# Nine warm-up products instead of five ahead of the first weight products

## The diff under test

The second warm-up set (PH:1), between the one-column bias products and the first two-column weight products, issues nine products instead of five. Nothing is moved, and no wait is changed. The five that were there stay, and `warmed` is signalled after the ninth.

```diff
--- before.py
+++ after.py
@@ -71,7 +71,7 @@
     return sum(len(leaves(i)[1]) for i in range(k + 1)) - 1
 
 
-WARM_UP = (12, 5, 4, 4, 4, 4)
+WARM_UP = (12, 9, 4, 4, 4, 4)
 
 
 class Signal:
```

## The program it belongs to

```python
h = jnp.maximum(_layernorm(x, axis=-1), 0.0)
x = x + L0(h, adj)      # 8-head attention, below
h = ...; x = x + L1(h, adj)   # one-head attention
h = ...; x = x + L2(h, adj)   # sum over neighbours, two-layer MLP
h = ...; x = x + L3(h, adj)   # five gated steps (GRU) over the graph

# L0
feat_proj = (feats @ fc_w + fc_b).reshape(bs, n, HEADS, dim).transpose(0, 2, 1, 3)
q = feat_proj @ q_w + q_b
k = feat_proj @ k_w + k_b
logits = q + jnp.swapaxes(k, -1, -2)
masked = leaky_relu(logits + (1.0 - adj) * NEG)
attn = softmax(masked)
out = (attn @ feat_proj) ... @ fp_w + fp_b + feats
return sigmoid(out)
```

## Baseline

| what | value |
|---|---|
| time before, median of 3 runs | 245.68 us (245.06 to 245.79) |
| the profiled execution's own time | 246.31 us |
| its span, slowest core (cores 1, 5 and 7: 244.5, 244.0, 244.5) | 244.5 us |
| spans of cores 0, 2, 3, 4, 6 | 244.2, 240.7, 243.3, 242.3, 242.6 us |
| mean granted clock, cores 0 to 7 | 0.982, 0.981, 0.997, 0.988, 0.988, 0.982, 0.988, 0.983 |
| TensorE (PE) busy on core 1 | 234.5 us, 96% of the span |
| VectorE, ScalarE, GpSimd busy on core 1 | 204.3, 192.6, 131.6 us |
| chain that ended last | PE 80%, DVE 6%, DMA 5%, POOL 3% |

### Its profile

One profiled execution on the slowest core, in us unless ns is written; L12 is line 12 of the kernel. 1 busy time (PEld: TensorE's weight loads), 2 busy tenths in 40 slices (PEclk: granted clock), 3 DMA queues, 4 the chain that ended last, 5 costly groups with the idle time before them and its releaser, 6 DMA issues.

```text
span 244.5 us, 5335 instructions; the slowest of 8 cores (240.7 to 244.5 us)
## 1 busy us (share of the span) xinstructions
PE 234.5 (96%) x1617; PEld 156.2 (64%) x1617; DVE 204.3 (84%) x503; ACT 192.6 (79%) x532; POOL 131.6 (54%) x155
## 2 busy tenths in 40 slices
PE   7999999999999999999999999889989999999991
PEld 2776567786886779878788685555434545555570
DVE  3256999999999999997998879768968889798995
ACT  3529999999999999999997694978946657566861
POOL 5323976699939596139544457362235354351361
PEclk9869999999999999999999999999999999999997
DMA  5998000000000000000001001060122132100014
GB/s 148 243 243 245 19 1 3 0 4 1 0 4 0 3 1 0 3 1 3 1 3 43 0 4 43 0 46 0 44 67 66 43 86 46 43 4 0 0 47 130
DMA packets 23534, 10.01 MB, mean 41 GB/s; under 512 B 13393, under 2 KB 22865, under 8 KB 23506
## 3 DMA queue, kind: packets, MB, share of 16 engines
q1 hardware_dynamic: 21378, 8.62, 15.1%
q10 hardware_dynamic: 2128, 1.05, 1.4%
HBM read 5.47 MB, written 1.05 MB: 27 GB/s over the span
## 4 chain that ended last, share of the span: by engine, by line
PE 80%; DVE 6%; DMA 5%; POOL 3%; issue 2%; ACT 2%; SPq 0%; DVEq 0%; POOLq 0%; ACTq 0%
PE banks L523 13%; PE banks L524 13%; PE banks L525 13%; PE banks L663 12%; PE banks L652 6%; DMA nat<-hs_lo 3%; PE banks L777 3%; PE banks L629 3%; PE banks L631 3%; PE banks L737 2%; PE banks L600 2%; PE banks L716 2%; PE banks L535 1%; PE banks L591 1%; DMA xw<-in_x 1%
## 5 line engine op out<-in xcount | busy, mean ns | idle before, releaser
L932 ACT ACTIVATE prob<-prob,negmax 128x128 f32<-128x128 f32 x128 | 49.4, 395 | 0.0
L1209 POOL TENSOR_TENSOR hs_lo<-hs,hs_hi 128x512 f16<-128x512 f32 x20 | 23.2, 1163 | 41.9 <-DVE hs_hi L1525 23.5
L1160 POOL TENSOR_TENSOR prob<-prob,rowinv 128x512 f32<-128x512 f32 x23 | 24.4, 1077 | 17.1 <-DVE rowinv L1358 17.1
L663 PEld LDWEIGHTS banks<-u_t,probT 128*128 128x128 f32 x256 | 30.1, 192 | 2.0 <-ACT prob L925 0.5
L663 PE MATMUL banks<-u_t,probT 128*128 128x128 f32 x256 | 31.3, 276 | 0.0
L932 ACT ACTIVATION_READ_ACCUMULATOR prob<-prob,negmax 128x1 f32 x128 | 24.9, 195 | 0.0
L523 PE MATMUL banks<-agg_hi_t,wih_hi 128*128 128x512 f16 (+1 forms) x63 | 23.2, 369 | 0.3 <-DVE agg_lo_t L1455 0.2
L523 PE MATMUL banks<-hs_hi,whh_hi 128*128 128x512 f16 (+1 forms) x63 | 23.2, 369 | 0.1
L524 PE MATMUL banks<-hs_lo,whh_hi 128*128 128x512 f16 (+1 forms) x63 | 23.2, 369 | 0.0
L525 PE MATMUL banks<-agg_hi_t,wih_lo 128*128 128x512 f16 (+1 forms) x63 | 23.2, 369 | 0.0
L525 PE MATMUL banks<-hs_hi,whh_lo 128*128 128x512 f16 (+1 forms) x63 | 23.2, 369 | 0.0
(11 more groups left out here) (211 smaller groups left out, 645.0 us busy)
## 6 DMA issues: line engine op xcount, KB each, us to landing
xw<-in_x SPq DMA_DIRECT2D x4, 256.0 KB, 6.7
adj_in<-in_adj SPq DMA_DIRECT2D x4, 256.0 KB, 7.0
out<-xw ACTq DMA_DIRECT2D x3, 256.0 KB, 2.6
weight_sb<-in_weight SPq DMA_DIRECT2D x1, 589.5 KB, 7.6
fc_sb<-in_fc SPq DMA_DIRECT2D x2, 256.0 KB, 5.5
fc_sb<-in_fc SPq DMA_DIRECT2D x1, 512.0 KB, 7.1
gru_sb<-in_gru SPq DMA_DIRECT2D x1, 512.0 KB, 9.7
out<-xw ACTq DMA_DIRECT2D x2, 128.0 KB, 2.3
```

What stands on the lines that cost most here:

```text
L663: last = mm(bank_of(st)[:, 0:D], probT[:, b % RPT, cols(h)], u_t[:, b % RU, cols(h)], start=(h == 0), stop=(h == HEADS - 1))
L932: a.activation(prob[:, b % RP, cols(h)], prob[:, b % RP, cols(h)], ACT.Exp, bias=negmax[:, b % RP, h:h + 1], accum_out=rowsum[:, b % RP, h ...
L1160: p.tensor_tensor(four(prob[:, b % RP, c]), four(prob[:, b % RP, c]), rowinv[:, b % RP, 4 * half:4 * half + 4].unsqueeze(2) .broadcast_to( ...
L1209: p.tensor_tensor(hs_lo[:, g, :], hs[:, g, :], hs_hi[:, g, :], ALU.subtract)\
```

## Timing with the edit

New time over old: 0.9956, so close to no change.

The kernel after takes 245.04 us (median of 20 executions, 243.72 to 247.02) against 245.93 us before (20 executions, 245.06 to 247.22): ratio 0.9956, 95% interval 0.9939 to 0.9974. By the ratio it is faster by 0.44%, about 1.1 us; the two medians lie 0.9 us apart. The forecast was a gain of 2 us, to 243.7 us.

The account below looks back on a forecast made before the run. The slowest core, core 1 with its clock at 0.50 over 12 to 16 us, was taken to set the time. Clock gain 3.3 less 0.6 gives 2.7 us, discounted to 2 us: 243.7 us, range 241.9 to 246.2 us.

Parts of the forecast that it names:

- The price: TensorE between 7 and 10 us: four added products cost 0.87 us, about 0.6 us on core 1's path, nothing on core 7's.
- The clock as the gain on one core: Core 1, 12 to 16 us: keeping the clock instead of 0.50 brings 3.3 us, less 0.6, a gain of 2.7 us.
- From one core to the slowest of eight: Whole kernel: the slowest core sets the time, so about half to three quarters of core 1's gain is taken, 2 us.
- the start of the sum: Time of the kernel before from which the gain was subtracted: 245.68 us, the median of 3 executions.
- the discount: Early stretch: one of eight cores may still fall, later and for a shorter while, so 2.7 us becomes 2 us.

Follow-up runs that it names:

- after, again: The kernel after the change (nine warm-ups), unchanged, run once more for more executions and a second trace: 246.06 us, ratio 0.9972 to the kernel before.

## Review

### Why the prediction missed the size

**What made the kernel faster.** On most of the cores whose TensorE clock would fall early, the four added products keep it at 2.4 GHz. In the profiled executions core 1 was granted 0.50 over 12 to 16 us before and 1.00 after, started the second weight products at 15.09 instead of 17.60 us, and ended at 241.7 instead of 244.5 us. The kernel's time, which is that of the slowest core, gained only 0.9 us by the medians (245.93 to 245.04 us) and 1.1 us by the ratio (0.9956, interval 0.9939 to 0.9974). Two things ate the rest: cores that kept the clock but waited longer for the DMA transposes of the last layer's state, and the few cores whose clock still fell. With TensorE's wait for those transposes taken away from both kernels, on another chip, no core's clock fell with nine warm-ups, and nine against five were worth 2.46 us: 241.87 against 244.33 us.

**The price: right in the product, near in what lands.** The prediction gave the four products 0.87 us, of which about 0.6 us would land on core 1's path. The group grew from 1.25 to 2.12 us, which is 0.87. Core 1's transposes started 0.67 us later, but 0.20 us of that is that the whole set began later in that execution (7.98 against 7.78 us). So the four products put 0.47 us on the path; that 0.67 comes near the forecast 0.6 is partly luck.

**The clock as the gain on one core: right.** The prediction gave core 1 a net gain of 2.7 us, 3.3 for the clock less 0.6. The trace shows 2.5 us at the second weight products (17.60 less 15.09), or 2.7 us with the later start of the set taken out, and 2.8 us in the span. That the wide products do it, and not the delay, was shown apart: with the four products replaced by four of two columns, the delay was nearly the same (0.81 us) and TensorE was busy throughout, the clock still fell to 0.50, and the time was the kernel before's (ratio 1.0002, 0.9969 to 1.0036).

**From one core to the slowest of eight: wrong.** This is the step that failed. The prediction discounted the 2.7 us to 2 us for a core that might still fall, and had no term for what else could make a core the slowest. It put at nothing the spread of the cores that keep their clock. A core's mean clock over its span tells the two kinds apart in most cases: 0.9915 or more where it held, under 0.9855 where it fell for long. Before the change the slowest core of every one of 21 executions on one chip had a mean under 0.9855. Fallen cores of that kind ended at a median of 244.4 us, and cores that had kept the clock at 241.8 us, so what the latter suffered later didn't matter. After the change the slowest core had 0.9915 or more in 12 of 20 executions on the first chip and in 6 of 10 on the second (there one stood at 0.992, where the kind is open). The median core on the first chip ended at 241.6 us, but the slowest of eight at 243.25 us. A small part of the miss is the start of the sum: it used 245.68 us, the median of 3 executions, where 20 give 245.93 us.

**What spreads the cores that keep their clock: above all the transposes.** In the profile after the change the last core to end, core 6 at 242.0 us, was the first to start the second weight products (14.13 us). Core 2 started them at 14.17 us and ended at 240.4 us. The waits of TensorE for the transposes (total, times, longest) of core 1 before the change, and of cores 2 and 6 after it:

```profile
PE banks L777 <- DMA nat<-hs_lo: 2.1, 2, 1.1
...
PE banks L777 <- DMA nat<-hs_lo: 1.4, 2, 1.2
...
PE banks L777 <- DMA nat<-hs_lo: 2.5, 2, 1.3
```

In a profile with thirteen warm-ups, the slowest of its seven executions, two cores that were level at 16 us ended 2.2 us apart (245.3 and 243.1 us); in the stretch from 180 us on, TensorE had waited 3.0 us for transposes on one and 0.9 us on the other. A core's span comes close to the start of its second weight products, plus its waits for the transposes, plus 225 us. In the five traces that have these waits the sum lies within 0.4 us of the span on 37 of 40 cores; the other three end 0.8 to 1.0 us later than it says, one of them with the clock fallen at 181 us. Some of them:

| kernel, core | second weight products | waits for transposes | sum with 225 | span |
|---|---|---|---|---|
| before, 1 | 17.60 | 2.1 | 244.7 | 244.5 |
| before, 2 | 14.26 | 1.7 | 241.0 | 240.7 |
| after, 1 | 15.09 | 1.8 | 241.9 | 241.7 |
| after, 2 | 14.17 | 1.4 | 240.6 | 240.4 |
| after, 6 | 14.13 | 2.5 | 241.6 | 242.0 |
| after, again, 5 (early fall) | 16.74 | 2.4 | 244.1 | 244.0 |
| thirteen, 1 | 15.99 | 4.3 | 245.3 | 245.3 |

The profile before showed 1.4 to 2.1 us of these waits on its eight cores, a narrow band. It said nothing of the 2.5 to 4.3 us seen on some cores in later ones. The start spreads the cores too: 14.13 to 15.13 us in the profile after the change. Without the wait, nine warm-ups gave times within 0.7 us (241.67 to 242.36), where 20 executions of the kernel after range over 3.3 us.

**The cores that still fall: a part of up to half, not settled.** Early falls did not vanish: one trace shows a core that waited 0.30 us for the fc weights, was granted 0.57 over 12 to 16 us and ended at 244.0 us. A mean under 0.9915 stood on 13 of 160 cores after the change, and such a core was the slowest in 8 of 20 executions. Leave these cores out, and the slowest of the others ends at a median of 242.55 us where the slowest of all ends at 243.25 us. So falls may account for up to 0.7 us of the 1.3 us between 243.7 and 245.04 us. That is the size of the discount that the prediction made for them. On the second chip the same step gives 0.15 us. How many of these fell early isn't known: a clock can also fall at 180 us, behind a 2.5 us wait for a transpose, as one core with thirteen warm-ups showed. That none of 40 cores fell once the wait was gone suggests that many of them fall late, without settling it. With thirteen warm-ups and the wait in place 1 of 56 cores had such a mean, against 14 of 80 with nine on the same chip, and the kernel took 245.77 us against 246.06 us. So there the falls saved may have paid for the four more products; the intervals touch. Why a transpose lands after 5 us instead of 2.4 us wasn't tried.

### What to carry to other kernels

A gain on the slowest of eight cores is not the gain on one core. Ask which core is slowest once the named cost is gone, and take its waits from several executions, since one profile can show a narrow part of their spread.

Warm-up products paid here around a stretch of one- and two-column products, in which the clock fell. The first four added ones brought 2.46 us and the next four cost 0.57 us, both measured with the transposes' wait taken away. With the wait in place the next four weren't shown to cost anything (245.77 against 246.06 us), and fewer cores fell. So count the falls that are left over many executions before you stop or go on.

### What the runs showed of the hardware

A busy TensorE was no sure sign of the full clock. With five warm-ups and four more two-column fp32 products, TensorE was busy 4.00 of 4 us from 8 to 12 us on cores 1 and 7 alike; over the next 4 us core 1 was granted 0.50 and core 7 1.00. In the two traces of the kernel after, with nine warm-ups of 512 fp16 columns, 15 of 16 cores had 1.00 over these 4 us.

DMA transposes of one queue and one size landed 2.3 to 5.5 us after issue, with a median of 2.4 us on every core, and behind a wait of 2.54 us for one, on one core, the clock was granted 0.60 over 180 to 184 us. Behind a wait of 2.15 us on another core it stayed at 1.00.

Equal programs on eight cores fall or hold: in the kernel before, core 2 with its five warm-ups at 8.01 us held, and core 1 at 7.78 us fell. The start of the set doesn't sort them by itself: with the two-column products added, a core at 7.42 us held and cores at 7.27 and 7.80 us fell. The Trainium skill, TensorE: Matmul & The Clock Gate, section "What's actually happening", says that the gate's observation runs freely and doesn't start anew with the kernel; the traces agree in so far as the same instruction list fell on some cores and executions and held on others.
